# ReLU attention of one stage: from VectorE to block-diagonal matmuls on TensorE

## The chip, the cores and the metric

The kernel runs on one core of one Trainium2 chip. The metric is the device time of one execution in microseconds (us). TensorE is PE in the profile (PEld its weight loads), VectorE DVE, ScalarE ACT, GpSimd POOL, SyncE SP.

## The reference

The whole program is twelve stages of a network over an activation x of 64 sequences with 128 positions and 128 channels (16 heads of 8). Only the first stage changes. It computes, for each position with four keys and four values of its own:

```python
q = (query @ Wq.T + bq) * hd ** (-0.5)
k = key @ Wk.T + bk
v = value @ Wv.T + bv
logits = jnp.einsum('bhld,bhsd->bhls', q, k)
out = jnp.einsum('bhls,bhsd->bhld', jax.nn.relu(logits), v)
rms = jnp.linalg.norm(out, axis=-1, keepdims=True) * 128 ** (-0.5)
out = norm_weight * (out / (rms + 1e-8)) * jax.nn.sigmoid(norm_gate * out)
out = out @ Wo.T + bo
```

Behind it the residual is added and the sum is normalised over the channels (mean and variance). All is in float32.

## The kernel before

x stays in SBUF for the whole program as [position, sequence, channel] (`keep_x`). Each stage is one function with an instruction stream per engine; semaphores set the order between engines, and the order within an engine is the order of the code. A barrier and the clearing of the stage's semaphores (`clear`, on POOL) stand between two stages; the next stage begins with its own loads from HBM.

The stage is `relu_attention`, tag `relu_attn`. Keys and values are projected once. Then 32 slots of two sequences run, written as a loop over pairs of slots with head and tail written out (`over_slots`). A slot copies its x (L2296, POOL), transposes it (L2338), makes queries on PE (L2345), and does all of the attention with positions on the partitions. DVE adds the bias (L2414), multiplies keys by queries (L2416), sums over the 8 channels of a head (L2421) and rectifies (L2423). POOL multiplies by the values (L2302), DVE sums over the four keys (L2429). Gate, mean square and the norm by it follow on DVE (L2432 to L2452), with the power on POOL (L2307) and the sigmoid on ACT (L2390). PE transposes the result (L2352) and projects it (L2357). DVE adds the residual (L2461), takes the moments (L2464, L2468) and normalises (L2479), with the power on POOL (L2312). While slot n attends, slot n-1 is in its gate and residual and slot n-2 in its norm.

## Time and profile before

| | |
|---|---|
| time, median of 3 runs | 8473.0 us (8463.94 to 8473.3) |
| the profiled execution's own time | 8486.1 us |
| its span | 8484.3 us |
| mean granted TensorE clock | 0.916 of full speed |
| PE busy over the span | 84% |
| DVE, ACT, POOL busy over the span | 69%, 52%, 36% |

The span runs from the first to the last instruction of the profiled execution. Busy shares are means over twelve stages with different bounds. TensorE's clock has two levels, 1.2 and 2.4 GHz, which the profile shows as 0.5 and 1.0; a share between them is a mixture.

### The profile page before, as it was taken

How to read it: one execution, taken by the hardware profiler on the slowest of the kernel's cores; microseconds unless marked ns; L12 is line 12 of the kernel's file. 1: busy time of each engine (PE TensorE's matmuls, PEld its weight loads, DVE VectorE, ACT ScalarE, POOL GpSimd, SP SyncE). 2: the span in 40 equal slices, each digit the busy share in tenths (PEclk: the TensorE clock that was granted, in tenths of full speed). 3: DMA queues.
4: the chain of work that ended last, by engine and by line, in shares of the span. 5: the costliest groups of instructions: out<-in, count | busy, mean ns of one | idle time of the engine just before them, and what ended most of it. 6: DMA issues, size and time to landing. Idle time of an engine off the chain costs nothing. (4 is left out here: it accounts for less than half of the span.)

```text
span 8484.3 us, 178541 instructions
## 1 busy us (share of the span) xinstructions
PE 7105.8 (84%) x51734; PEld 4424.0 (52%) x52020; DVE 5814.5 (69%) x13344; ACT 4425.8 (52%) x14985; POOL 3051.6 (36%) x3813
## 2 busy tenths in 40 slices
PE   2389888889999988748999389998997888888895
PEld 1156555566666654425665256664553444444563
DVE  7968577654444447787776556666764888888687
ACT  0057366544333335536776156752223777777662
POOL 3356377630000027773222422231002333333465
PEclk5589899959999999988999689999998999999996
DMA  0000000000000000000000000000000000000000
GB/s 26 0 5 3 6 0 0 2 29 1 1 1 1 1 5 0 0 1 6 0 0 3 7 4 0 0 3 12 0 0 20 0 0 0 0 0 0 4 3 22
DMA packets 47181, 35.04 MB, mean 4 GB/s; under 512 B 26006, under 2 KB 41774, under 8 KB 46329
## 3 DMA queue, kind: packets, MB, share of 16 engines
q1 hardware_dynamic: 46969, 32.34, 1.4%
q8 instruction: 117, 1.92, 0.1%
q14 instruction: 95, 0.78, 0.0%
HBM read 28.13 MB, written 4.19 MB: 4 GB/s over the span
## 5 line engine op out<-in xcount | busy, mean ns | idle before, releaser
L1837 PEld LDWEIGHTS l_moe_y<-l_moe_wd,l_moe_hg 128*128 128x128 f32 x5888 | 729.4, 191 | 334.3 <-DVE l_moe_hg L2017 209.9
L1837 PE MATMUL l_moe_y<-l_moe_wd,l_moe_hg 128*128 128x128 f32 x5888 | 814.9, 281 | 29.2 <-DVE l_moe_hg L2017 23.8
L3234 ACT ACTIVATE l_attn_prob<-l_attn_score,l_attn_negmax 128x128 f32<-128x128 f32 x2048 | 729.1, 382 | 152.0 <-DVE l_attn_negmax L3361 151.7
L1810 PE MATMUL l_moe_u<-l_moe_xT,l_moe_wu 128*128 128x512 f32 x1472 | 761.2, 599 | 13.0 <-issue 12.8
L2017 DVE TENSOR_TENSOR l_moe_hg<-l_moe_h,l_moe_g 128x512 f32<-128x512 f32 x512 | 352.0, 687 | 580.8 <-ACT l_moe_h L1894 575.1
L1894 ACT ACTIVATE l_moe_h<-l_moe_u,l_moe_ub 128x512 f32<-128x512 f32 x576 | 393.8, 686 | 677.7 <-PE l_moe_u L1810 677.5
L499 ACT ACTIVATE l2x_a_prob<-l2x_a_score,l2x_a_negmax 128x128 f32<-128x128 f32 (+1 forms) x2048 | 679.3, 351 | 82.0 <-DVE l2x_a_negmax L617 81.9
L1764 POOL TENSOR_TENSOR l_moe_rstd<-l_moe_rstd,keep_minus_half 128x4 f32<-128x4 f32 x32 | 35.3, 1102 | 1651.6 <-DVE l_moe_rstd L2042 1651.6
L3114 PE MATMUL l_attn_score<-l_attn_kd,l_attn_qk 128*128 128x512 f32 x1024 | 526.0, 595 | 0.0
L3234 ACT ACTIVATION_READ_ACCUMULATOR l_attn_prob<-l_attn_score,l_attn_negmax 128x1 f32 x2048 | 453.0, 221 | 0.0
L342 PE MATMUL l2x_a_score<-l2x_a_kd,l2x_a_qT 128*128 128x512 f32 (+1 forms) x1024 | 439.2, 511 | 0.0
L3361 DVE TENSOR_REDUCE l_attn_negmax<-l_attn_score 128x4 f32<-128x512 f32 x512 | 350.6, 685 | 123.4 <-ACT l_attn_prob L3234 98.9
L499 ACT ACTIVATION_READ_ACCUMULATOR l2x_a_prob<-l2x_a_score,l2x_a_negmax 128x1 f32 x2048 | 434.0, 212 | 0.0
L1466 ACT ACTIVATE l_attn_pT<-l_attn_turned 128x512 f32<-128x512 f32 x384 | 223.7, 617 | 383.1 <-PE l_attn_turned L1324 383.1
L3126 PE MATMUL l_attn_turned<-keep_ident,l_attn_prob 128*128 128x128 f32 x2048 | 335.9, 286 | 104.5 <-ACT l_attn_prob L3234 104.5
L1552 DVE TENSOR_REDUCE l_attn_negmax<-l_attn_score 128x8 f32<-128x1024 f32 x256 | 301.6, 1220 | 168.6 <-PE l_attn_score L1307 95.6
L971 ACT ACTIVATE l_xattn_pT<-l_xattn_turned 77x512 f32<-77x512 f32 x512 | 290.2, 590 | 197.4 <-PE l_xattn_turned L872 197.4
L354 PE MATMUL l2x_a_turned<-keep_ident,l2x_a_prob 128*128 128x128 f32 (+1 forms) x2048 | 338.6, 288 | 8.7 <-ACT l2x_a_prob L499 3.2
L1201 POOL TENSOR_TENSOR l_attn_half<-l_attn_prob 128x1024 f32<-128x1024 f32 x128 | 300.8, 2350 | 111.3 <-issue 87.9
L1337 PE MATMUL l_attn_out<-l_attn_pT,l_attn_vd 128*32 128x128 f32 x4096 | 218.1, 284 | 137.0 <-DVE l_attn_r L1588 77.0
L3126 PEld LDWEIGHTS l_attn_turned<-keep_ident,l_attn_prob 128*128 128x128 f32 x2048 | 214.5, 140 | 216.2 <-ACT l_attn_prob L3234 140.8
L872 PE MATMUL l_xattn_turned<-keep_ident,l_xattn_prob 128*77 128x128 f32 x2048 | 322.6, 292 | 2.3 <-ACT l_xattn_prob L966 0.8
(473 smaller groups left out, 18700.0 us busy)
## 6 DMA issues: line engine op xcount, KB each, us to landing
out<-keep_x SPq DMA_DIRECT2D x1, 4096.0 KB, 15.9
l_xattn_kin<-in_ctxT SPq DMA_DIRECT2D x128, 19.2 KB, 2.0
l_moe_wu<-in_l_moe_wu SPq DMA_DIRECT2D x1, 2304.0 KB
l_moe_wd<-in_l_moe_wd SPq DMA_DIRECT2D x1, 2304.0 KB
l_xattn_cin<-in_ctxT SPq DMA_DIRECT2D x64, 19.2 KB, 2.0
l2x_ctx_c<-in_ctx SPq DMA_DIRECT2D x1, 1232.0 KB
l_compress_wck<-in_l_attn_wck SPq DMA_DIRECT2D x1, 1024.0 KB, 5.0
l_compress_wcv<-in_l_attn_wcv SPq DMA_DIRECT2D x1, 1024.0 KB, 7.0
```

What stands on the lines that cost most here:

```text
L342: mm = pe.matmul(score[c % 2][:, :, 0:keys], qT[p][:, c % chunks, :], kd[0][:, c, :, :], start=True, stop=not causal, skip_group_check=True)
L354: mm = pe.transpose(turned[c % 2][0:keys, j, :], prob[c % 2][:, j, :], ident[:])
L499: e = act.activation(prob[c % 2][:, j, :], logits[:, j, 0:keys], ACT.Exp, bias=negmax[c % 2][:, j:j + 1], accum_out=sums[p][:, head:head + 1])
L872: mm = pe.transpose(turned[c % 2][0:keys, j, :], prob[p][:, 4 * j + c, 0:keys], ident[:])
L1810: pe.matmul(u_b[(p * J + j) % 2][:], wu[:, j, :], xT[p][:], start=True, stop=True).then_inc(sem["up_ready"], 1)
L1837: mm = pe.matmul(y_b[:, s, :], hg[(p * J + j) % 2][:, s * S:(s + 1) * S], wd[:, j, :], start=(j == 0 and s == 0 and not gate_bias), stop=( ...
L1894: i = act.activation(h[(p * J + j) % 2][:], u_b[(p * J + j) % 2][:], func, scale=scale, **(dict(bias=ub[:, j:j + 1]) if bias else {}))
L2017: i = dve.tensor_tensor(hg[(p * J + j) % 2][:], a[:], g_b[k % 2][:], ALU.mult)
L3114: pe.matmul(score[b][:], qk[p][:, 0, :], kd[:, c, :, :], start=True, stop=False, skip_group_check=True)
L3126: mm = pe.transpose(turned[w % 2][:, j, :], prob[w % 2][:, j, :], ident[:])
L3234: i = act.activation(prob[b][:, j, :], score[b][:, j, :], ACT.Exp, bias=negmax[b][:, j:j + 1], accum_out=sums[p][:, b, 4 * j + c:4 * j + c ...
L3361: dve.tensor_reduce(negmax[w % 2][:], score[w % 2][:], AX.X, ALU.max, negate=True)\
```

## The change

The stage is written anew, in phases that each run over all the work, rather than a pipeline of slots.

Setup. 15 loads in place of 12. Keys are projected with channels on the partitions (`kT`, L2327 and L2421). POOL makes from them `kd` (L2298), for each position a block-diagonal weight of 128 channels by 64 (head, key). Values are projected (L2329), repeated by row-tiled matmuls with a 0/1 matrix `rep` (`repeat_values`, L2352) and masked by DVE (`mask_values`, L2496) into `vd`, for each position a weight of 64 (head, key) by 128 channels. DVE folds the norm's weight into Wo.

Queries. 16 groups of four sequences: x is transposed directly (`turn_x`, L2335), ACT copies it (L2427), one matmul of 512 columns makes the queries (L2342). DVE (even groups, L2490) and ACT (odd groups, L2432) add the bias and write into `qs` [channel, position, sequence], so that a write steps over 64 elements. When all x is transposed, POOL adds the output bias to x in place (L2303).

Blocks. Eight blocks of 16 positions: `logits` (L2367), 16 matmuls of 64x64 in two column tiles, for all 64 sequences at once; `rectify` (L2509, DVE); `weigh` (L2380), 16 matmuls in two row tiles. ACT takes the sigmoid (L2447) and the square (L2448), which goes over `qs`; DVE multiplies by the gate into `gT` (L2522).

Sums. `sums_of_squares` (L2388) sums the squares over channels, one matmul for each sequence, with a slice of `qs` as the weights and a column of ones. DVE, POOL (L2306) and DVE again make 1 / (rms + 1e-8), `inv`, for all sequences at once.

Projection. 16 groups: four matmuls with slices of `gT` as weights (`product`, L2398), ACT multiplies by `inv` (`scale`, L2456), POOL adds x (`residual`, L2311), DVE takes the moments (`moments`), POOL the power (`root`, L2315), DVE the shift (`centre`, L2550), ACT normalises (`norm`, L2464).

The core of the new streams (nearly every line of the old function is removed; buffers and most waits are left out):

```diff
         @block.gpsimd
         def _(pool):
...
+            for c in range(4):
+                at = slice(32 * c, 32 * c + 32)
+                shape = [E, 32, HEADS, K]
+                pool.tensor_tensor(kd[:, at], kT[:, at, :].unsqueeze(2).broadcast_to(shape),
+                                   own[:].unsqueeze(1).unsqueeze(3).broadcast_to(shape), ALU.mult)\
+                    .then_inc(sem["kd_ready"], 1)
+            pool.wait_ge(sem["x_turned"], groups)
+            for g in range(groups):
+                pool.tensor_tensor(x[:, 4 * g:4 * g + 4, :], x[:, 4 * g:4 * g + 4, :],
+                                   rows["bo"][:].unsqueeze(1).broadcast_to([S, G, E]), ALU.add).then_inc(sem["bias_added"], 1)
+            pool.wait_ge(sem["inv_step"], 1)
+            pool.tensor_tensor(inv[:], inv[:], half[:].broadcast_to([S, SEQS]), ALU.pow).then_inc(sem["rms_ready"], 1)
+
+            def residual(g):
+                pool.wait_ge(sem["scaled"], g + 1)
+                pool.wait_ge(sem["bias_added"], g + 1)
+                pool.tensor_tensor(r[g % 3][:], r[g % 3][:], x[:, 4 * g:4 * g + 4, :], ALU.add).then_inc(sem["r_ready"], 1)
+
+            def root(g):
+                pool.wait_ge(sem["var_ready"], g + 1)
+                pool.tensor_tensor(rstd[g % 2][:], rstd[g % 2][:], keep["minus_half"][:].broadcast_to([S, G]), ALU.pow)\
+                    .then_inc(sem["rstd_ready"], 1)
+
+            residual(0)
+            for g in range(groups):
+                if g + 1 < groups:
+                    residual(g + 1)
+                root(g)
...
         @block.tensor
         def _(pe):
...
+            def turn_x(g):
+                reach(pe, sem["xT_copied"], g - 1)
                 for s in range(G):
+                    mm = pe.transpose(b[g % 2][:, s, :], x[:, 4 * g + s, :], ident[:])
                 mm.then_inc(sem["x_turned"], 1)
 
+            def queries(g):
+                pe.wait_ge(sem["xT_copied"], g + 1)
+                if g >= 2:
+                    pe.wait_ge(sem["q_odd" if g % 2 else "q_even"], g // 2)
+                pe.matmul(b[2 + g % 2][:], w["wq"][:], xT[g % 2][:], start=True, stop=True).then_inc(sem["q_ready"], 1)
...
+                for c in range(4):
+                    for q in range(4):
+                        rows_at = slice(32 * q, 32 * q + 32)
+                        mm = pe.matmul(b[4 + q][:, c, :], rep[rows_at, c, :], vb[rows_at, j, :], start=True, stop=True,
+                                       tile_position=(32 * q, 0), skip_group_check=True)
...
+                for c in range(8):
+                    for i in range(2):
+                        s = 16 * t + 2 * c + i
+                        mm = pe.matmul(l_b[64 * i:64 * i + 64, c, :], kd[:, s], qs[:, s, :], start=True, stop=True,
+                                       tile_position=(0, 64 * i), skip_group_check=True)
...
+                for c in range(8):
+                    for i in range(2):
+                        o_b = b[4 + 2 * (t % 2) + i][:].rearrange("p a c -> p (a c)").rearrange("p (c n) -> p c n", n=SEQS)
+                        mm = pe.matmul(o_b[:, c, :], vd[64 * i:64 * i + 64, 8 * t + c, :],
+                                       relu[t % 2][64 * i:64 * i + 64, 64 * c:64 * c + 64], start=True, stop=True,
+                                       tile_position=(64 * i, 0), skip_group_check=True)
...
+                for n in range(SEQS):
+                    mm = pe.matmul(b[2][:].rearrange("p a c -> p (a c)")[:, n:n + 1], qs[:, :, n], ones[:],
+                                   start=True, stop=True)
...
+                    mm = pe.matmul(b[4 + g % 4][:, s, :], gT[:, :, 4 * g + s], w["wo"][:], start=True, stop=True)
                 mm.then_inc(sem["y_ready"], 1)
...
+            logits(0)
+            for t in range(T):
+                if t + 1 < T:
+                    logits(t + 1)
+                weigh(t)
+            sums_of_squares()
+            for g in range(groups):
+                product(g)
...
         @block.scalar
         def _(act):
...
+            def odd_queries(g):
+                act.wait_ge(sem["q_ready"], g + 1)
+                act.activation(qs[:, :, 4 * g:4 * g + 4].rearrange("e s n -> e n s"), b[2 + g % 2][:], ACT.Identity,
+                               bias=cols["cq"][:, 0:1]).then_inc(sem["q_odd"], 1)
...
+                act.activation(sig[i][:], o_b, ACT.Sigmoid, scale=cols["gain"][:, 0:1]).then_inc(sem["sig_ready"], 1)
+                act.activation(qs[:, 16 * t + i:16 * t + 16:2, :], o_b, ACT.Square).then_inc(sem["squared"], 1)
...
+            def scale(g):
+                act.wait_ge(sem["y_ready"], g + 1)
+                reach(act, sem["normed"], g - 2)
+                for s in range(G):
+                    i = act.activation(r[g % 3][:, s, :], b[4 + g % 4][:, s, :], ACT.Copy,
+                                       scale=inv[:, 4 * g + s:4 * g + s + 1])
+                i.then_inc(sem["scaled"], 1)
+
+            def norm(g):
+                act.wait_ge(sem["shift_ready"], g + 1)
+                act.wait_ge(sem["rstd_ready"], g + 1)
+                for s in range(G):
+                    i = act.activation(x[:, 4 * g + s, :], r[g % 3][:, s, :], ACT.Identity, bias=shift[g % 2][:, s:s + 1],
+                                       scale=rstd[g % 2][:, s:s + 1])
+                i.then_inc(sem["normed"], 1)
+
+            scale(0)
+            scale(1)
+            for g in range(groups):
+                norm(g)
+                if g + 2 < groups:
+                    scale(g + 2)
...
         @block.vector
         def _(dve):
...
+            dve.wait_ge(sem["sums_ready"], 1)
+            dve.tensor_scalar(inv[:], b[2][:].rearrange("p a c -> p (a c)")[:, 0:SEQS], 1.0 / E, None, ALU.mult)\
+               .then_inc(sem["inv_step"], 1)
+            dve.wait_ge(sem["rms_ready"], 1)
+            dve.tensor_scalar(inv[:], inv[:], 1e-8, None, ALU.add).then_inc(sem["inv_step"], 1)
+            dve.wait_ge(sem["inv_step"], 2)
+            dve.reciprocal(inv[:], inv[:]).then_inc(sem["inv_ready"], 1)
+
+            def moments(g):
+                p = g % 2
+                dve.wait_ge(sem["r_ready"], g + 1)
                 for s in range(G):
+                    i = dve.bn_stats(stats[p][:, s, :], r[g % 3][:, s, :])
+                i.then_inc(sem["stats_ready"], 1)
+                wait_alone(dve, sem["stats_ready"], g + 1, keep["passed"])
+                reach(dve, sem["normed"], g - 1)
                 for s in range(G):
+                    i = dve.bn_aggr(mv[p][:, s, :], stats[p][:, s, :])
+                i.then_inc(sem["mv_ready"], 1)
+                dve.wait_ge(sem["mv_ready"], g + 1)
                 dve.tensor_scalar(rstd[p][:], mv[p][:, :, 1], LN_EPS, None, ALU.add).then_inc(sem["var_ready"], 1)
 
+            def centre(g):
+                p = g % 2
+                dve.wait_ge(sem["rstd_ready"], g + 1)
+                dve.scalar_tensor_tensor(out=shift[p][:], in0=mv[p][:, :, 0], scalar=-1.0, in1=rstd[p][:],
+                                         op0=ALU.mult, op1=ALU.mult).then_inc(sem["shift_ready"], 1)
+
+            for g in range(groups):
+                moments(g)
+                centre(g)
```

On POOL, in the loop before (`ms` is the mean square, `rstd` the variance) the rows of one slot are these:

```order
L2302 TENSOR_TENSOR relu_attn_prod<-relu_attn_v,relu_attn_logit 128x1024
L2307 TENSOR_TENSOR relu_attn_ms<-relu_attn_ms,relu_attn_half 128x2
L2296 COPY relu_attn_xin<-keep_x 128x256
L2312 TENSOR_TENSOR relu_attn_rstd<-relu_attn_rstd,keep_minus_half 128x2
L2317 TENSOR_TENSOR relu_attn_xb<-keep_x,relu_attn_bo 128x256
```

Every one of them stands once per slot. In the changed kernel the same engine has, from the start of the stage to the second group of the projection:

```order
L2298 TENSOR_TENSOR relu_attn_kd<-relu_attn_kT,relu_attn_own 128x2048 x4
L2303 TENSOR_TENSOR keep_x<-keep_x,relu_attn_bo 128x512 x16
L2306 TENSOR_TENSOR relu_attn_inv<-relu_attn_inv,relu_attn_half 128x64
L2311 TENSOR_TENSOR relu_attn_r<-relu_attn_r,keep_x 128x512 x2
L2315 TENSOR_TENSOR relu_attn_rstd<-relu_attn_rstd,keep_minus_half 128x4
L2311 TENSOR_TENSOR relu_attn_r<-relu_attn_r,keep_x 128x512
L2315 TENSOR_TENSOR relu_attn_rstd<-relu_attn_rstd,keep_minus_half 128x4
```

The power of the root mean square has moved out of the slots into a single instruction for all sequences. The power of the norm (L2315) now stands behind the residual of the next group (L2311), and so on to the last group.

On PE, a slot of the loop before (with the loop's register rows):

```order
L2338 MATMUL relu_attn_x_b<-keep_ident,relu_attn_xin 128x128 x2
L66 ISA
L2345 MATMUL relu_attn_q_b<-relu_attn_wq,relu_attn_xT 128x128 x2
L66 REGISTER_ALU
L2352 MATMUL relu_attn_t_b<-keep_ident,relu_attn_on 128x128 x2
L2357 MATMUL relu_attn_y_b<-relu_attn_wo,relu_attn_oT 128x128 x2
```

Transposes and queries of one slot stand ahead of the projection of the slot before it. In the changed kernel the last two blocks, the sums and the projection stand on PE in this order:

```order
L2367 MATMUL relu_attn_b<-relu_attn_qs,relu_attn_kd 64x64 x16
L2380 MATMUL relu_attn_b<-relu_attn_relu,relu_attn_vd 128x64 x16
L2367 MATMUL relu_attn_b<-relu_attn_qs,relu_attn_kd 64x64 x16
L2380 MATMUL relu_attn_b<-relu_attn_relu,relu_attn_vd 128x64 x32
L2388 MATMUL relu_attn_b<-relu_attn_ones,relu_attn_qs 128x1 x64
L2398 MATMUL relu_attn_b<-relu_attn_wo,relu_attn_gT 128x128 x64
```

The projection (L2398) has moved behind all attention, and between them stand the 64 matmuls of one column (L2388).

## Rows read from the trace of the kernel before

**Rows 1.** Timeline of the stage's start and end (start, length, engine, line).

```profile
19.04 0.34 SPq L78 DMA_DIRECT2D relu_attn_wq<-in_relu_attn_wq  x1
...
24.16 0.43 SPq L78 DMA_DIRECT2D relu_attn_valueT<-in_relu_attn_valueT  x1
27.09 0.50 PEld L2330 LDWEIGHTS relu_attn_k_b<-relu_attn_wk,relu_attn_keyT 128*128 128x128 f32 x2 [27.09 <-DMA relu_attn_valueT<-in_relu_attn_valueT]
...
424.99 0.60 DVE L2479 TENSOR_SCALAR keep_x<-relu_attn_r,relu_attn_mv,relu_attn_rstd 128x128 f32<-128x128 f32 x2 [0.82 <-POOL relu_attn_rstd L2324]
428.39 0.33 SPq L78 DMA_DIRECT2D l_xattn_wq<-in_l_xattn_wq  x1
```

**Rows 2.** The stage's long stretch: length; PE, PEld, DVE, ACT, POOL; clock, DMA.

```profile
33.00:428.40 395.40, 121.49 (x384) 77.82 (x384) 363.24 (x736) 39.15 (x97) 145.16 (x160) 0.50 0.00 0
```

**Rows 3.** Costliest groups by line, the stage: busy us, mean ns, idle before.

```profile
L2302 POOL TENSOR_TENSOR relu_attn_prod<-relu_attn_v,relu_attn_logit 128x1024 f32<-128x1024 f32 x32 | 62.8, 1961 | 79.6 <-DVE relu_attn_logit L2423 79.6
L2429 DVE TENSOR_REDUCE relu_attn_o<-relu_attn_prod 128x256 f32<-128x1024 f32 x32 | 60.6, 1895 | 2.1 <-POOL relu_attn_prod L2302 2.1
...
L2421 DVE TENSOR_REDUCE relu_attn_logit<-relu_attn_prod 128x128 f32<-128x1024 f32 x32 | 39.0, 1220 | 1.1
...
L2470 DVE TENSOR_SCALAR relu_attn_rstd<-relu_attn_mv 128x2 f32<-128x2 f32 x32 | 5.4, 169 | 1.1
...
L2403 DVE TENSOR_TENSOR relu_attn_v<-relu_attn_v_b,relu_attn_bv 128x512 f32<-128x512 f32 x2 | 1.3, 681 | 0.0
```

**Rows 4.** Timeline of PE in the compress stage, whose groups look alike.

```profile
6376.94 1.11 PE L2872 MATMUL l_compress_x<-keep_ident,l_compress_xin 128*128 128x128 f32 x4 [15.97 <-DMA l_compress_wcv<-in_l_attn_wcv]
...
6379.71 1.91 PE L2881 MATMUL l_compress_fk<-l_compress_xT,l_compress_wk 128*128 128x512 f32 x2
...
6382.92 0.60 PE L2872 MATMUL l_compress_x<-keep_ident,l_compress_xin 128*128 128x128 f32 x4
6383.35 1.02 PE L2881 MATMUL l_compress_fk<-l_compress_xT,l_compress_wk 128*128 128x512 f32 x2
6384.22 1.02 PE L2881 MATMUL l_compress_fv<-l_compress_xT,l_compress_wv 128*128 128x512 f32 x2
...
6415.01 27.66 PE L2888 MATMUL l_compress_ck<-l_compress_k,l_compress_wck 128*128 128x512 f32 x32
```

**Rows 5.** Timeline of weight loads: at half clock, and at full clock.

```profile
27.47 0.55 PEld L2331 LDWEIGHTS relu_attn_v_b<-relu_attn_wv,relu_attn_valueT 128*128 128x128 f32 x2
...
2212.79 0.97 PEld L1794 LDWEIGHTS l_moe_r<-l_moe_wr,l_moe_xT 128*128 128x128 f32 x8
```

**Rows 6.** Timeline of PE: 32 passes in 32-row tiles.

```profile
1199.86 1.17 PE L1301 MATMUL l_attn_score<-l_attn_kd,l_attn_qT 32*128 32x128 f32 x32
```

**Rows 7.** ACT: groups by line with pointer operands, and two in a row.

```profile
L1894 ACT ACTIVATE l2x_f_h<-l2x_f_u,l2x_f_ub 128x512 f32<-128x512 f32 x64 | 44.0, 687 | 53.3 <-PE l2x_f_u L1810 52.1
...
L2235 ACT ACTIVATE l2x_ctxn<-l2x_ctx_turned,l2x_ctx_aff 64x308 f32<-64x308 f32 x16 | 9.0, 604 | 155.5 <-PE l2x_ctx_turned L2227 155.5
...
L448 ACT ACTIVATE l2x_a_xT<-l2x_a_misc,l2x_a_aff 128x128 f32<-128x128 f32 x5 | 2.3, 466 | 10.0 <-PE l2x_a_misc L291 10.0
...
L942 ACT ACTIVATE l_xattn_qT<-l_xattn_misc,l_xattn_qbs 128x128 f32<-128x128 f32 x64 | 23.5, 367 | 41.8 <-PE l_xattn_misc L854 36.8 <-PE l_xattn_misc L851 3.5 <-PE l_xattn_misc L849 1.5
...
4901.04 1.12 ACT L2235 ACTIVATE l2x_ctxn<-l2x_ctx_turned,l2x_ctx_aff 64x308 f32<-64x308 f32 x2 [0.32 <-PE l2x_ctx_turned L2227]
```

**Rows 8.** POOL: two power lines (min/median/max ns), and a residual's addition by group.

```profile
L2200 POOL TENSOR_TENSOR l2x_ctx_rstd<-l2x_ctx_rstd,keep_minus_half x1: 10516/10516/10516, 4883.8 to 4883.8; 77x64 f32<-77x64 f32 x1
...
L1764 POOL TENSOR_TENSOR l_moe_rstd<-l_moe_rstd,keep_minus_half x32: 1017/1018/1222, 1986.1 to 6363.4; 128x4 f32<-128x4 f32 x32
...
L1755 POOL TENSOR_TENSOR l_moe_xb<-keep_x,l_moe_ob 128x512 f32<-128x512 f32 x5 | 6.3, 1263 | 0.0
```

**Rows 9.** Busy time in compress and the one-head stage, columns as in rows 2.

```profile
6382.40:6415.00 32.60, 32.60 (x118) 16.65 (x117) 10.37 (x15) 17.32 (x29) 7.36 (x12) 1.00 0.00 0
1661.80:1911.00 249.20, 208.51 (x788) 159.60 (x788) 124.04 (x538) 102.89 (x390) 82.66 (x196) 0.50 0.09 26
```

More of the change, by code:

```diff
@@ L2252, in relu_attention @@
         sb, bank, sems = tensors(ctx, nc, tag)
-        w = {n: sb(n, [E, E]) for n in ("wq", "wk", "wv", "wo")}
-        b = {n: sb(n, [S, E]) for n in ("bq", "bk", "bv", "bo", "weight", "gain")}
-        rowsT = {n: sb(n, [E, K, S]) for n in ("keyT", "valueT")}
-        loads = [(t[:], d[f"{tag}_{n}"]) for m in (w, b, rowsT) for n, t in m.items()]
-        kk, vv = sb("k", [S, K, E]), sb("v", [S, G, K, E])
-        half = sb("half", [S, 1])
-        xin = [sb(f"xin{i}", [S, G, E]) for i in range(2)]
@@ L2272, in relu_attention @@
-        r = [sb(f"r{i}", [S, G, E]) for i in range(2)]
-        stats = sb("stats", [S, G, 6])
+        w = {n: sb(n, [E, E]) for n in ("wk", "wv", "wq", "wo")}
+        cols = {n: sb(n, [E, 1]) for n in ("cq", "ck", "weight", "gain")}
+        rows = {n: sb(n, [S, E]) for n in ("bv", "bo", "vm")}
+        keys, values_in = sb("keyT", [E, S, K]), sb("valueT", [E, S, K])
+        own, rep = sb("own", [E, HEADS]), sb("rep", [S, 4, S])
+        loads = [(w["wk"][:], d[tag + "_wk"]), (keys[:], d[tag + "_keyT"]), (cols["ck"][:], d[tag + "_ck"]),
+                 (own[:], d["own"]), (w["wv"][:], d[tag + "_wv"]), (values_in[:], d[tag + "_valueT"]),
+                 (w["wq"][:], d[tag + "_wq"]), (cols["cq"][:], d[tag + "_cq"])]
@@ new lines, in relu_attention @@
+        loads += [(rows[n][:], d[f"{tag}_{n}"]) for n in ("bv", "bo", "vm")]
+        loads += [(rep[:], d[tag + "_rep"]), (w["wo"][:], d[tag + "_wo"])]
+        loads += [(cols[n][:], d[f"{tag}_{n}"]) for n in ("weight", "gain")]
+        kT = sb("kT", [E, S, K])
+        vb = sb("vb", [S, 4, E])
+        kd = sb("kd", [E, S, HEADS, K])
+        vd = sb("vd", [S, S // 2, E])
+        qs = sb("qs", [E, S, SEQS])
+        gT = sb("gT", [E, S, SEQS])
+        xT = [sb(f"xT{i}", [E, G * S]) for i in range(2)]
@@ L2328, in _ @@
             pe.wait_ge(sem["weights"], n_loads)
-            for s in range(K):
-                pe.matmul(k_b[:, s, :], rowsT["keyT"][:, s, :], w["wk"][:], start=True, stop=True)
-                mm = pe.matmul(v_b[:, s, :], rowsT["valueT"][:, s, :], w["wv"][:], start=True, stop=True)
-            mm.then_inc(sem["kv_ready"], 1)
-            def turn_x(n, p):
-                pe.wait_ge(sem["xin_ready"], n + 1)
-                reach(pe, sem["xT_copied"], n)
+            pe.matmul(b[4][:], w["wk"][:], keys[:], start=True, stop=True).then_inc(sem["k_ready"], 1)
@@ L2372, in _ @@
+            turn_x(0)
+            for g in range(groups):
+                if g + 1 < groups:
+                    turn_x(g + 1)
+                queries(g)
+                if g % 3 == 2 and g < 12:
+                    repeat_values(g // 3)
+            logits(0)
[6 more added lines that the diff above has]
+                product(g)
         @block.scalar
@@ L2493, in _ @@
-            over_slots(dve, slot, count)
-            gated_norm(count - 1, 1)
-            norm(count - 2, 0)
-            residual(count - 1, 1)
-            norm(count - 1, 1)
+            dve.tensor_scalar(w["wo"][:], w["wo"][:], cols["weight"][:, 0:1], None, ALU.mult)
+            dve.tensor_scalar(cols["ck"][:], cols["ck"][:], D ** -0.5, None, ALU.mult).then_inc(sem["setup"], 1)
+            dve.wait_ge(sem["v_ready"], 1)
+            dve.tensor_tensor(vb[:], b[5][:], rows["bv"][:].unsqueeze(1).broadcast_to([S, 4, E]), ALU.add)\
+               .then_inc(sem["v_copied"], 1)
@@ new lines, in _, with rectify @@
+            for g in range(groups):
+                if g % 2 == 0:
+                    even_queries(g)
+                if g % 3 == 2 and g < 12:
+                    mask_values(g // 3)
+            def rectify(t):
+                dve.wait_ge(sem["logits_ready"], t + 1)
+                reach(dve, sem["out_ready"], t - 1)
+                dve.tensor_scalar(relu[t % 2][:], b[t % 2][:].rearrange("p a c -> p (a c)"), 0.0, None, ALU.max)\
+                   .then_inc(sem["relu_done"], 1)
+            rectify(0)
```

273 lines of the change are left out of this document (102 added, 171 removed).

## The prediction, as put on record before the changed kernel was run

> **What bounds the kernel now.** I read the stretches first. The changed stage runs from its first load at 19.04 us to the first load of the next stage at 428.39 [rows 1], 409.4 us. Every stage ends at a barrier, so its neighbours are not moved: the change is worth the difference in the length of this stage. In its long stretch VectorE (DVE) is busy 363.2 of 395.4 us, ScalarE 39.2 and GpSimd (POOL) 145.2 [rows 2]. The reader is to see that DVE is the bound and TensorE (PE), at 121.5, is not. Then the groups by line: the products, sums over 8 and 4 elements, gate and norm are DVE's, each slot of two sequences anew. L2429, which reads every 128th element, takes 1895 against 1220 ns for L2421, which reads the same number in a row, and it waits for POOL hardly at all (2.1 us in 32 times) [rows 3]. There are 32 slots, so one costs 395.4 / 32 = 12.4 us [rows 2], nearly all of it DVE's.
>
> **The change, as a sum.** All per-slot DVE work goes. The new stage is a chain of seven parts, each of which ends before the next can (from the order of the waits in the code); I price each with rows.
>
> Loads. 15 instead of 12, issued every (24.16 - 19.04) / 11 = 0.465 us; from the start of the last issue to the first matmul it was 2.93 us [rows 1]. The last issue starts at 19.04 + 14 x 0.465 = 25.55, the first matmul at 28.5. Keys and values: one f32 matmul is two passes; at the low clock a pass over 512 columns takes about 0.86 (L2881, two in 1.91 with their tail) [rows 4], a weight load at most 0.28 (two in 0.55) [rows 5]. 1.9 for keys, 4 x 0.43 for values: 3.6. This part: 13.1.
>
> Queries. Per group of four sequences: four transposes, 0.108 each, and two passes of 0.43, as the compress stage does per group at full clock (6382.92 to 6383.35 and to 6384.22) [rows 4]: 1.30, sixteen times 20.8. Four times `repeat_values`, 32 passes in 32-row tiles: 1.17 for as many of L1301 [rows 6], 4.7 in all. The stage starts at half clock; compress needed until 6382.4 from its first matmul at 6376.94, so I add half of these 5.5 us, 2.7. Draining the last eviction 1.2. Sum 29.5. ACT (one copy and half an eviction per group, at most 0.69 each by L1894 [rows 7]) and DVE (0.68 by L2403, PSUM to SBUF) are hidden behind PE. The eviction writes every 64th element: if that costs as much as L2429's reading, 1.55 times, it is 1.07 per two groups on either engine, still hidden. POOL builds `kd` behind this: four instructions of twice L2302's size, some 3.9 each [rows 3], 15.7 of the 29.5, and then, as it overwrites the x that PE transposes, only after the last transpose adds the output bias, 16 x 1.26 (L1755) [rows 8], beside the next two parts (57 us). Were these covers gone, they would cost up to 16 and 20.
>
> Blocks. Eight blocks of 16 logit and 16 value matmuls. Value matmuls go in pairs of row tiles, two passes: 16 rounds, each as long as a load of 128 weight columns, 0.97 / 8 = 0.12 (L1794, full clock) [rows 5], or 1.17 / 8 = 0.146 of L1301 as the upper end: 2.0 with the hop. The logit matmuls have half as many weight columns: 1.1. So 3.1 to 3.2 a block on PE; ACT has two sigmoids and two squares, 4 x 0.69 less overlap, about 2.5, DVE three passes of 0.68. PE bounds it: 8 x 3.2, filling 2.0, the last squares 2.4. Part: 30.
>
> Sums of squares. 64 f32 matmuls with one moving column, so 128 weight loads of 128 columns, each column 256 bytes from the one before. No row shows a weight load with a stride. The nearest is L2888, which streams 512 columns 64 bytes apart: 27.66 / 32 = 0.86 us a pass at full clock, 1.67 ns a column, where L2881 streams them in a row in half of it [rows 4]. For 128 columns that is 0.214, and a weight load without a stride takes as much at half clock (two in 0.55 with their tail [rows 5]). I take 0.214 at either clock: 27.5. Bounds: 0.12 at full clock if the stride is free, 15; twice 0.214, if clock and stride multiply, 54.8.
>
> Inverse norm. DVE scale, POOL power over 128x64, DVE add and reciprocal. L2200, a power over 77x64, takes 10.52 [rows 8]; the DVE steps 0.17 each by L2470 [rows 3], hops 0.6. Part: 11.7. Nothing hides it: `scale(0)` waits for it, and all of the next part is behind that.
>
> Projection and norm, 16 groups. Here the order of POOL makes a ring: `root(k+1)` stands behind `residual(k+2)`, which waits for `scale(k+2)`, which on ACT stands behind `norm(k)`, which waits for `centre(k)` and `root(k)`. So each group pays norm + scale + residual + root + centre in a row. A norm is four activations with two pointers on 128x128: 466 ns each (L448); L2235 shows that two in a row overlap by 2 x 0.604 - 1.12 = 0.09: 1.60. A scale, one pointer, 367 ns (L942): 1.20 [rows 7]. Residual 1.26 (L1755), root 1.02 (L1764) [rows 8], centre 0.17, hops 0.2 (three; POOL to DVE is 2.1 / 32 = 0.07 in L2429's row [rows 3]). Loop: 5.45, fourteen times 76.3. Up to the end of `root(0)` 5.4 (scale, two residuals, root, hops), after `root(14)` 4.9 (the last moments 1.6, root, centre, norm): 86.6. PE (8 passes, 8 loads a group, 3.4 at half clock), DVE (about 1.7) and the strided weights up to 0.68 a load are hidden in 5.45.
>
> Exit. 425.59 to 428.39 is 2.8 for 27 semaphores [rows 1]; 34 of them 3.1 (estimate).
>
> Sum: 13.1 + 29.5 + 30 + 27.5 + 11.7 + 86.6 + 3.1 = 201.5, against 409.4: 207.9 saved. The profiled execution is 8486.1 (span 8484.3), 13 above the median of the runs shown; it should come to 8278, and the median, 8473.0 - 207.9, to **8265**.
>
> The Trainium skill speaks against one term: TensorE: Matmul & The Clock Gate, "LDWEIGHTS (loading the stationary operand)", prices a weight load by its columns alone, at columns / 1.2 ns, 107 ns for 128 of them, whatever their spacing. By that the sums are 128 x 0.107 = 13.7 and the time 8251. The trace has contiguous loads at 121 ns each, tail included [rows 5], near it, and none with a stride. SBUF — State Buffer, "Door 1: The DMA port swizzle", on the other hand lets every access that enters a new 16-byte line pay; L2888 agrees with that one for the moving side, with twice the time.
>
> **Rivals.**
> A, half rate in the two matmul parts. The one-head stage kept PE busy 208.5 of 249.2 us and stayed at 0.50; compress, busy without a gap, had 1.00 [rows 9]. If the new stage stays at half clock: queries 16 x 2.57 + 4 x 2.35 + 1.2 = 51.7, blocks 54, and 46 us are lost: 8311. If only the tiles of the blocks don't run side by side, 21 more: 8286. For it: the changed stage before ran at 0.50 throughout [rows 2]. Against it: the query part has no wait on PE's path.
> B, clock and stride multiply in the sums (loads of 0.43): 27 more, 8292. For it: they would start right after a drain. Against: a limit of the memory would not change with PE's clock.
> C, strided weight loads cost nothing extra and the clock is full: sums 128 x 0.12 = 15, 12 us less, 8253. For it: in [rows 5] a load goes by its columns and the clock; against it, L2888. It is what the first of the two pages of the Trainium skill would have.
> D, the ring is not closed (ACT alone bounds the last part, 2.8 a group): 52 instead of 86.6, 8231. The order of POOL speaks against it.
> E, not faster. Mechanism: the strided weight load, place: sums and projection. With a price p a load the sums cost 128p, and the projection, 8p a group, outgrows the ring above p = 0.68. 128p - 27.5 + 128p - 87 = 208 gives p = 1.26 us; from there the kernel is not faster, 8473 or more. That is 9.8 ns a column, six times what L2888 shows; the pace of DVE's strided L2429 is 1.85 ns an element.
>
> **How the numbers follow.** Forecast 0.50 (its own range 8250 to 8282), A 0.18, B 0.12, C 0.10, D 0.05, E 0.03; 0.02 is left for a stage between 8320 and 8473. The predicted time is the forecast's. The range 8235 to 8320 takes in A, B and C, and leaves out D, E and the rest, 0.10. 0.2% of 8473, 17 us, is about what a measurement of this kernel tells from no change; every case but E is far beyond it: faster 0.96, same 0.01, slower 0.03.
>
> **What would show it.** Next stage's first load at 220 instead of 428. `relu_attn_b<-...keyT` from 28.5; granted clock near 1.0 from some 6 us after it until the blocks end near 102; 128 weight loads in 27 us; one POOL power of 10.5; after it a root every 5.45 us, with ACT idle about half of each period before `scale` or `norm`. Wrong, if the weight loads of the sums are not near 0.21, if the clock in the query part is 0.5, or if roots come every 3 us.

## The result, and the profile after

The changed kernel takes 8230.2 us (median of 4 runs, 8224.48 to 8233.81), the kernel before, measured beside it, 8471.8 (4 runs, 8463.94 to 8473.3): a ratio of 0.9713 [0.970, 0.9725], 241.6 us less. The forecast was 8265, and 8230 lies 5 us below its range. The profiled execution took 8231.2 us (span 8229.4, granted clock 0.933); against the 8486.1 of before that is 254.9 less.

The changed stage in its phases: length; busy time of PE, PEld, DVE, ACT, POOL; granted clock, DMA share, GB/s. Behind the dots stand four pieces: the end of the blocks' matmuls with the two halves of PE's wait behind them, and the part of the inverse in which the clock is up. The last two rows are the stage behind.

```profile
19.00:28.09 9.09, 0.00 (x1) 0.01 (x1) 0.20 (x5) 0.00 (x0) 0.00 (x0) 1.00 0.53 138
28.09:31.66 3.57, 3.57 (x10) 2.54 (x11) 0.33 (x2) 1.40 (x2) 0.00 (x0) 1.00 0.00 0
31.66:62.10 30.44, 27.83 (x225) 16.74 (x225) 19.21 (x25) 18.83 (x26) 18.50 (x8) 1.00 0.00 1
62.10:89.29 27.19, 24.10 (x512) 22.94 (x512) 15.34 (x23) 18.83 (x33) 15.77 (x13) 0.98 0.01 4
89.29:117.20 27.91, 27.91 (x129) 27.91 (x129) 0.69 (x1) 0.00 (x0) 0.00 (x0) 0.50 0.00 1
117.20:128.95 11.75, 7.11 (x33) 6.92 (x32) 0.97 (x3) 0.00 (x0) 10.55 (x1) 0.65 0.00 0
128.95:211.99 83.04, 25.03 (x96) 21.81 (x96) 24.11 (x160) 42.71 (x128) 35.96 (x32) 0.50 0.00 0
211.99:214.91 2.92, 0.00 (x0) 0.00 (x0) 0.00 (x0) 0.00 (x1) 0.00 (x0) 0.50 0.00 0
...
62.10:86.95 24.85, 24.10 (x512) 22.94 (x512) 14.28 (x22) 16.59 (x29) 15.77 (x13) 1.00 0.02 4
86.95:88.08 1.13, 0.00 (x1) 0.00 (x0) 0.36 (x1) 1.08 (x3) 0.00 (x0) 1.00 0.00 0
88.08:89.29 1.21, 0.00 (x0) 0.00 (x0) 0.69 (x1) 1.16 (x3) 0.00 (x0) 0.50 0.00 0
...
122.30:125.60 3.30, 2.01 (x10) 1.82 (x9) 0.00 (x0) 0.00 (x0) 3.30 (x1) 1.00 0.00 0
...
214.90:241.70 26.80, 9.97 (x40) 6.24 (x41) 8.32 (x11) 5.28 (x11) 4.15 (x7) 0.50 0.07 15
241.70:641.50 399.80, 384.37 (x4188) 248.78 (x4187) 320.92 (x701) 282.10 (x630) 266.83 (x378) 1.00 0.02 3
```

The profile has no record of the clock before 33.5, and the view prints 1.00 there. By the pace of the work PE was at half clock until then: eight transposes at 31.66 take 1.92, four at 34.39 only 0.60.

The timeline of the same kernel at the stage's ends, at two of its transposes, in one block, in its sums, in one period of its projection, and at the turn of a loop far behind it:

```profile
18.99 0.34 SPq L78 DMA_DIRECT2D relu_attn_wk<-in_relu_attn_wk  x1
...
31.66 1.92 PE L2335 MATMUL relu_attn_b<-keep_ident,keep_x 128*128 128x128 f32 x8
...
34.39 0.60 PE L2335 MATMUL relu_attn_b<-keep_ident,keep_x 128*128 128x128 f32 x4
...
78.10 1.15 PE L2367 MATMUL relu_attn_b<-relu_attn_qs,relu_attn_kd 128*64 128x64 f32 x32
79.18 2.00 PE L2380 MATMUL relu_attn_b<-relu_attn_relu,relu_attn_vd 64*128 64x64 f32 x32
...
89.29 27.83 PEld L2388 LDWEIGHTS relu_attn_b<-relu_attn_ones,relu_attn_qs 128*128 128x128 f32 x128 [2.48 <-ACT relu_attn_qs L2448]
...
122.05 2.07 PEld L2398 LDWEIGHTS relu_attn_b<-relu_attn_wo,relu_attn_gT 128*128 128x128 f32 x9
...
169.67 1.02 POOL L2315 TENSOR_TENSOR relu_attn_rstd<-relu_attn_rstd,keep_minus_half 128x4 f32<-128x4 f32 x1
170.72 0.16 DVE L2550 SCALAR_TENSOR_TENSOR relu_attn_shift<-relu_attn_mv,relu_attn_rstd 128x4 f32<-128x4 f32 x1 [3.54 <-POOL relu_attn_rstd L2315]
...
170.93 1.65 ACT L2464 ACTIVATE keep_x<-relu_attn_r,relu_attn_shift,relu_attn_rstd 128x128 f32<-128x128 f32 x4 [2.56 <-DVE relu_attn_shift L2550]
...
172.48 1.11 ACT L2456 ACTIVATE relu_attn_r<-relu_attn_b,relu_attn_inv 128x128 f32<-128x128 f32 x4
...
173.66 1.27 POOL L2311 TENSOR_TENSOR relu_attn_r<-relu_attn_r,keep_x 128x512 f32<-128x512 f32 x1 [2.97 <-ACT relu_attn_r L2456]
174.89 1.02 POOL L2315 TENSOR_TENSOR relu_attn_rstd<-relu_attn_rstd,keep_minus_half 128x4 f32<-128x4 f32 x1
...
214.91 0.33 SPq L78 DMA_DIRECT2D l_xattn_wq<-in_l_xattn_wq  x1
...
1966.67 0.60 PE L1801 MATMUL l_moe_r<-keep_ident,l_moe_parts 128*24 128x128 f32 x4
1967.11 1.02 PE L1810 MATMUL l_moe_u<-l_moe_xT,l_moe_wu 128*128 128x512 f32 x2
```

And its groups by line in the stage, those that the forecast priced from [rows 3, 7, 8]:

```profile
L2464 ACT ACTIVATE keep_x<-relu_attn_r,relu_attn_shift,relu_attn_rstd 128x128 f32<-128x128 f32 x64 | 26.3, 481 | 40.3 <-DVE relu_attn_shift L2550 40.3
...
L2456 ACT ACTIVATE relu_attn_r<-relu_attn_b,relu_attn_inv 128x128 f32<-128x128 f32 x64 | 17.7, 356 | 39.7 <-DVE relu_attn_inv L2531 39.7
...
L2298 POOL TENSOR_TENSOR relu_attn_kd<-relu_attn_kT,relu_attn_own 128x2048 f32<-128x2048 f32 x4 | 14.5, 3667 | 31.9 <-ACT relu_attn_kT L2421 31.9
...
L2432 ACT ACTIVATE relu_attn_qs<-relu_attn_b,relu_attn_cq 128x512 f32<-128x512 f32 x8 | 9.2, 1145 | 3.6 <-PE relu_attn_b L2342 3.6
...
L2490 DVE TENSOR_SCALAR relu_attn_qs<-relu_attn_b,relu_attn_cq 128x512 f32<-128x512 f32 x8 | 8.8, 1094 | 6.5 <-PE relu_attn_b L2342 6.5
```

The reader is to see three things. The stage runs from 18.99 to 214.91, 195.9 us instead of the 409.4 of [rows 1]; DVE, which filled the long stretch in [rows 2], is now never busy for more than two thirds of a phase. In the projection the busiest engine, ACT, is busy for about half (42.7 of 83.0): the roots stand at 169.67 and 174.89, 5.22 apart, and between them each step begins where the one ahead ends, which is the ring of the forecast. And the sums run at half clock from end to end, back to back, with 128 weight loads in 27.83. The clock had fallen at 88.1, while PE waited for the last squares; the first matmul of the sums starts at 89.29.

How the 254.9 us of the two profiled executions divide, each stage measured from its first load to the first load of the next:

| stage | before | after | difference |
|---|---|---|---|
| the changed one | 409.4 | 195.9 | -213.4 |
| the one behind it (`row_attention`, tag `l_xattn`) | 449.3 | 426.6 | -22.8 |
| the first expert stage (`l_moe`) | 1220.2 | 1200.7 | -19.6 |
| the last `l_xattn` | 432.1 | 427.6 | -4.5 |
| all others together | | | +5.5 |

So 41 us come from stages whose code is the same. The experiments had to say which of them belong to the change.

### The profile page after: what moved, and what is told of

It reads as the page before. It is cut to its first block and busy times, and to the rows that moved or that the text cites. A ratio compares the mean times of both kernels' runs of the same rounds, so it can differ in the third digit from the quotient of the medians.

```text
span 8229.4 us, 178658 instructions
## 1 busy us (share of the span) xinstructions
PE 7092.7 (86%) x52622; PEld 4426.1 (54%) x52622; DVE 5514.6 (67%) x12822; ACT 4473.4 (54%) x15074; POOL 2993.4 (36%) x3706
## 5 line engine op out<-in xcount | busy, mean ns | idle before, releaser
L1552 DVE TENSOR_REDUCE l_attn_negmax<-l_attn_score 128x8 f32<-128x1024 f32 x256 | 301.4, 1219 | 164.7 <-PE l_attn_score L1307 92.9
L3093 POOL TENSOR_TENSOR l_attn_later<-l_attn_more,l_attn_before 128x1024 f32<-128x1024 f32 x64 | 185.9, 2904 | 375.7 <-DVE l_attn_more L3379 375.7
```

Source lines behind the costliest of these rows:

```text
L1552: dve.tensor_reduce(negmax[p][:, 8 * b:8 * b + 8], score[:, 8 * b:8 * b + 8, :], AX.X, ALU.max, negate=True).then_inc(sem["max_ready"], 1)
```

## The experiments

In the diffs, `before` and `after` say which kernel is edited.

**Is the 22.8 us of the next stage the change's?** In that stage the clock stands at half for a while and then rises. In `before` it rose 80 us after the stage's start, in the changed kernel 27 us after it. Either what the changed stage did makes it rise sooner, or where in time the stage happens to begin decides it, which differs from execution to execution. Three kernels start the stage some 0.6 us later per extra ACT copy:

```diff
 (after, late3; late1 and late5 have 1 and 5)
+            for t in (xT[0], relu[0], relu[1], sig[0], sig[1])[:3]:
+                act.activation(t[:] if len(t.shape) == 2 else t[:].rearrange("p a c -> p (a c)"), xT[1][:], ACT.Copy)
```

> The changed kernel with one more copy of 512 columns (0.6 us) at the end of the attention stage on ScalarE, so that the next stage starts 0.6 us later and does the same work. Theory P (the next stage is 23 us shorter because the moments at which TensorE's clock can rise fell well on its work): its length depends on the start, so over the three delays it takes values between 426 and 449 us, not all the same. Rival H (the changed stage leaves TensorE in a state from which the clock rises sooner): 426 to 428 us at every delay.

> The same with three copies, 1.6 us later. P: the clock rises at another distance from the start of the next stage than the 27 us of the changed kernel, and the stage is longer by up to 23 us. H: 27 us, 426 to 428 us.

> The same with five copies, 2.6 us later. P: again another distance; at least one of the three delays gives a next stage of more than 432 us. H: 27 us, 426 to 428 us.

They took 8230.0, 8231.3 and 8240.5 us; the stage behind was 430.9, 427.0 and 440.2 us long, with the clock up after 36.7, 27.6 and 58.7 us. That is no steady function of the delay, and two of the three are far from the 27 us that a cause in the changed stage would give every time. A fourth kernel gives PE two filler matmuls of 512 columns at that stage's start, in the kernel before:

```diff
 (before, before_warm)
             scores(0, 0)
+            for _ in range(2):
+                pe.matmul(turned[1][:], ident[:], x[:, 0:4, :], start=True, stop=True)
```

> The kernel before, with two matmuls of 512 columns (their result is not used) put into the next stage's only long wait of TensorE, ahead of its loop; the attention stage is untouched. Both theories: if the 80 us at half clock are the cost, the clock rises within 35 us of the stage's start, the next stage falls from 449 to about 427 us, and the whole from 8472 to 8450. If the clock has no part in it: 449 us or more.

It took 8478.0. The stage was 425.9 long (clock up after 23.3), 23.4 less than in `before`, and yet the kernel was not faster: its expert stage was 1244.0. What settles the question is the same kernels once more:

> The changed kernel, profiled once more. If the moments at which the clock can rise differ from one execution to the next, the next stage (426.6 us in the first profile) takes another time, 426 to 449; the first expert stage stays at 1199 to 1201 us with no long branch. If the kernel alone sets both: 426 to 428.

> The kernel before, profiled once more. The next stage takes 426 to 449 us (449.3 in the first profile) if the moments differ from one execution to the next, 448 to 450 if the kernel sets it; the five long branches of the first expert stage come again, 1215 to 1245 us.

The changed kernel again: 8241.8, the kernel before again: 8474.8. The stretches of the stage at half clock and behind, of the kernel before in its first profile and then of the changed kernel in its second (columns as above; those of the changed kernel's first profile are the last two there):

```profile
428.40:508.00 79.60, 62.80 (x370) 38.81 (x371) 33.56 (x60) 28.64 (x62) 26.06 (x38) 0.50 0.03 7
508.00:877.70 369.70, 354.05 (x3857) 229.33 (x3857) 296.30 (x652) 258.80 (x580) 244.80 (x346) 0.99 0.02 3
```

```profile
214.50:283.80 69.30, 52.71 (x307) 32.76 (x307) 28.82 (x49) 24.14 (x52) 21.83 (x32) 0.50 0.03 7
283.80:658.90 375.10, 359.86 (x3922) 232.88 (x3920) 300.95 (x663) 263.67 (x589) 249.48 (x352) 1.00 0.02 3
```

Without any edit the changed kernel's stage was 444.4 this time (clock up after 69 us, not 27), and that of the kernel before 428.2 instead of 449.3. Both kernels show a long stage and a short one, so this part of the difference is the luck of two profiles. It is not the change's. In the 14 profiles without filler the rise lies at only a few places, and the length goes with it: 26.8 to 27.9 us after the start (stage 426.6 to 428.2), near 36.6 (431), 58.7 (440), 69.3 (444.4) and 80.0 (449.3). What picks the place was not found.

Does the filler at least make the rise steady? It was added, three matmuls of it, to the changed kernel and to the faster version below.

> The changed kernel with the same three matmuls: the next stage takes 423 to 430 us, the clock rises within 30 us of its start. Rival: anywhere from 426 to 449.

> The same with three matmuls of 512 columns (not used) in TensorE's long wait ahead of the loop of the next stage. If what that stage's time hangs on is where the clock rises: it rises before the loop in every execution, the stage takes 423 to 430 us, and the runs lie closer together, their median 0 to 12 us below ring4_timed. If the clock is not it: no difference, or the 3 us more that the matmuls take.

The stage was 427.2 and 426.1, so all three kernels with filler were at 427.2 or less; of the 14 profiles without it 5 were. In all three the clock rose 22.9 to 25.2 us after the start, earlier than in any of the 14. In time it bought nothing that shows: the faster version took 8197.2 with filler (5 runs, 8189.8 to 8198.1; ratio 0.9665 [0.965, 0.9679]) and 8196.5 without (8193.6 to 8218.3). Only the spread is narrower. Whether the filler fixes the rise is not settled by this.

**Is the 19.6 us of the expert stage the change's?** That stage loops over pairs of slots; by the trace's records a turn is 1,657 instructions of PE, weight loads and the sequencer's own among them. In `before` PE pauses at each of the loop's five turns. The rows are the timeline at one of them, the DMA queues over all five, and what the loop's first line waited for over the whole span (us, times, PE and PEld counted apart):

```profile
2199.68 0.60 PE L1801 MATMUL l_moe_r<-keep_ident,l_moe_parts 128*24 128x128 f32 x4
2202.80 0.69 PE L1810 MATMUL l_moe_u<-l_moe_xT,l_moe_wu 128*128 128x512 f32 x1 [2.52 <-issue]
```

```profile
q8 instruction: 37, 0.61, 0.4%
q14 instruction: 20, 0.16, 0.1%
```

```profile
  issue: 32.8, 24
```

PE waits 2.52 us for nothing but its own issue. The branch record of PE's sequencer there lasts 3.6 us, and the five of them 3.4 to 3.8 each, 18.1 in all; over the five turns 37 packets of instructions of 0.61 MB / 37 = 16.5 KB arrive in queue 8. In the changed kernel the same turn (1966.67 and 1967.11 above) has no gap, its branch takes 0.2 us, and over the same five turns its queues moved

```profile
DMA packets 0, 0.00 MB, mean 0 GB/s; under 512 B 0, under 2 KB 0, under 8 KB 0
```

Two theories: the place of the loop in PE's instruction stream decides, which the changed stage shifts; or the new stage leaves something else behind that spares the pauses. So the stream was shifted and nothing else: ten matmuls of one element in `before` (two passes, each with its load: 40 instructions) where PE waits for loads anyway, and 56 of them (224 instructions) in the changed kernel, beside the projection.

```diff
 (before, before_pad)
         def _(pe):
+            for _ in range(10):
+                pe.matmul(t_b[0:1, 0, 0:1], ident[:, 0:1], ident[:, 0:1], start=True, stop=True)
 (after, after_pad)
                 product(g)
+            for _ in range(56):
+                pe.matmul(b[0][0:1, 0, 0:1], ones[:], ones[:], start=True, stop=True)
```

> The kernel before with ten matmuls of one element (not used) on TensorE ahead of the first wait for loads, where it is idle: nothing else changes, but all of TensorE's later code stands 40 instructions further on. Theory C (the 20 us by which the first expert stage is shorter behind the change come from where the code of its loop stands: before, each turn of that loop waits 3.4 to 3.9 us for its code): the five long branches are gone, the instruction queue moves about 80 packets and not 117, and the expert stage takes about 1200 us, 20 less than in the kernel before. Rival L (it is the luck of TensorE's clock): 117 packets, five long branches and 1220 us or more.

> The changed kernel with 56 matmuls of one element (not used) on TensorE behind the projection, where it is idle; the code behind them moves on by 224 instructions. C: five branches of 3.4 to 3.9 us come back in the first expert stage, about 117 packets, and that stage takes 1220 to 1245 us. L: 79 packets and 1199 to 1201 us.

The shifted kernel before took 8455.6 (8477.4 for the unshifted one on that chip): its branches are short (0.2), its queue 8 moved nothing over the five turns (queue 14 moved 23 packets, so that one does not go with the pauses), and the stage is 1204.2. The shifted changed kernel took 8278.0: the pauses are there, 3.45 to 3.77 each, and the stage is 1243.0. The same two views of it:

```profile
q8 instruction: 35, 0.57, 0.4%
```

```profile
  issue: 33.1, 24
```

The first theory holds: a shift takes the pauses from the one kernel and gives them to the other. Not every shift does: by the traces `before_warm` (8 instructions) keeps the pauses, and `after_warm` (12) and `sums_block`, below (258), stay without. Which places pause is not known. What they cost: without pauses the stage was 1199 to 1204 in all 13 such profiles, with them 1220.2, 1227.5 (`before`, twice), 1243.0 and 1244.0 (`after_pad`, `before_warm`). The pauses alone are 18; the rest is clock, since in these four the stage spent 42.6, 63.5, 85.9 and 90.3 us at half clock against 35 to 43. Half of what exceeds 39, added to the 18, gives 20, 30, 42 and 44 (an estimate), as measured within 3.

The Trainium skill, Runtime: NRT & Kernel Launch, "Instruction fetch mechanics", says that an engine's instructions stream through a store of its own, filled in 16 KiB blocks, and that a taken branch whose target is not in the current window of two blocks waits for a fetch. The packets of 16.5 KB agree. It also gives PE's store 2048 instructions. A loop of 1,657 fits in that and not in two blocks of 256, so by the one figure no turn should pause and by the other every turn (an estimate from the page's figures). The runs show neither: it depends on where the loop lies.

**What does a weight load cost, the stride or the clock?** The sums ran at half clock, where 0.214 could come from the clock alone and say nothing of the stride. One kernel takes as weights of each matmul 128 neighbouring elements, two positions of all sequences, instead of every 64th; it sums other elements than the reference does.

```diff
 (after, sums_contig)
-                    mm = pe.matmul(b[2][:].rearrange("p a c -> p (a c)")[:, n:n + 1], qs[:, :, n], ones[:],
+                    mm = pe.matmul(b[2][:].rearrange("p a c -> p (a c)")[:, n:n + 1], qs[:, 2 * n:2 * n + 2, :], ones[:],
```

> The changed kernel with the weights of the 64 sums of squares taken as 128 elements in a row, so it sums other elements than it should; the count of instructions is the same. Theory H (at half clock a load of 128 columns takes 0.21 to 0.22 us with and without the stride): 27 to 28 us for the sums, stage 195 to 197. Rival S (the stride is what the sums pay): about 14 us, stage 182.

It took 8229.7, and its weight loads (timeline)

```profile
89.05 27.38 PEld L2388 LDWEIGHTS relu_attn_b<-relu_attn_ones,relu_attn_qs 128*128 128x128 f32 x128 [2.48 <-ACT relu_attn_qs L2448]
```

go from 27.83 to 27.38: 0.214 each, against 0.217 with the stride. At half clock the stride costs next to nothing; the clock alone sets the pace. At full clock it is otherwise. The changed kernel's first loads of the projection, also strided, run while the clock is 1.00 (122.30 to 125.60): nine in 2.07 from 122.05 on (the row above), one starting 0.22 after the other, twice the 0.12 of contiguous loads at that clock [rows 5]. So clock and stride do not multiply; the slower of the two counts. The rule for LDWEIGHTS that the forecast weighed (the Trainium skill, TensorE: Matmul & The Clock Gate, "LDWEIGHTS (loading the stationary operand)"), 107 ns for 128 columns whatever their spacing, does not hold for these nine.

**Can the sums be hidden?** Another kernel makes them block by block behind `weigh` of the next block, with contiguous weights and a transpose of the result at the end:

```diff
 (after, sums_block)
...
+            def sums_of_squares(t):
+                pe.wait_ge(sem["squared"], 2 * (t + 1))
+                for s in range(16 * t, 16 * t + 16):
+                    mm = pe.matmul(b[2][0:SEQS, 0, s:s + 1], qs[:, s, :], ones[:], start=True, stop=True)
                 mm.then_inc(sem["sums_ready"], 1)
...
                 weigh(t)
-            sums_of_squares()
+                if t:
+                    sums_of_squares(t - 1)
+            sums_of_squares(T - 1)
+            turn_sums()
```

> The changed kernel with the sums of squares moved into the blocks: for each position one matmul whose weights are its 64 sequences, which stand in a row, behind the value matmuls of the next block, and one transpose of the 64x128 sums at the end. Theory (contiguous loads of 64 columns at full clock cost about 0.055 us): 32 loads add 1.8 us to each block of 3.0, the 27.8 us of sums are gone, one transpose and one copy add about 1: stage 196 - 27.8 + 14 + 1 = 183 us. Rival (so much work of one column lets the clock fall): blocks of 9 us, stage 215 us or more.

I had expected a gain, and it lost: the stage takes 205.4, 9.5 more than in the changed kernel. (The one execution took 8255.2, 25 more, but its next stage had one of the long lengths, 444.4.) Its windows and its timeline of PE in the blocks:

```profile
62.50:72.00 9.50, 9.43 (x213) 9.19 (x215) 4.06 (x6) 5.60 (x9) 9.50 (x8) 1.00 0.01 3
72.00:130.00 58.00, 57.62 (x578) 56.12 (x573) 12.96 (x20) 13.46 (x24) 9.21 (x7) 0.50 0.01 2
```

```profile
69.53 1.97 PE L2389 MATMUL relu_attn_b<-relu_attn_ones,relu_attn_qs 128*64 128x1 f32 x31
...
94.23 3.46 PE L2389 MATMUL relu_attn_b<-relu_attn_ones,relu_attn_qs 128*64 128x1 f32 x31
...
99.54 3.68 PE L2381 MATMUL relu_attn_b<-relu_attn_relu,relu_attn_vd 64*128 64x64 f32 x32
103.15 3.04 PE L2389 MATMUL relu_attn_b<-relu_attn_ones,relu_attn_qs 128*64 128x1 f32 x27
```

PE is busy without a gap, and still the clock falls at 72.0, soon after the first one-column matmuls, and stays at half. A block takes 103.15 - 94.23 = 8.92 instead of the 3.0 of the changed kernel (78.10 to about 81.1), and not only by the one-column matmuls: the value matmuls of a block go from 2.00 to 3.68. The work was moved beside work that runs at half clock from then on.

**Is the ring the bound of the projection?** A fourth buffer for `r` and a new order on ACT let `scale` run three groups ahead, so that `norm(k)` no longer stands between a `scale` and the `residual` that `root` stands behind:

```diff
 (after, ring4)
-        r = [sb(f"r{i}", [S, G, E]) for i in range(3)]
+        r = [sb(f"r{i}", [S, G, E]) for i in range(4)]
...
-                reach(act, sem["normed"], g - 2)
+                reach(act, sem["normed"], g - 3)
...
+            scale(2)
             for g in range(groups):
                 norm(g)
-                if g + 2 < groups:
-                    scale(g + 2)
+                if g + 3 < groups:
+                    scale(g + 3)
```

> The changed kernel with four buffers for the residual and ScalarE's scale three groups ahead of its norm, so that POOL's power of one group no longer waits for the norm of the group before. Theory R (the projection part is a ring of norm, scale, residual, power and centre, 5.22 us a group): ScalarE becomes the bound, 1.65 + 1.11 = 2.8 us a group, and the attention stage falls from 196 to about 160 us. Rival (TensorE's strided products at half clock or POOL bound it): 3.5 us a group or more, stage 172 us or more.

> The kernel with the opened ring of ring4, timed. Stage 164 to 166 us; the whole 31 us below the change: 8199, between 8190 and 8206; the next stage anywhere from 426 to 449 us.

One execution took 8193.5, with the stage 164.7 long. The median is 8196.5 (5 runs, 8193.6 to 8218.3) against 8473.3 for the kernel before: 0.9674 [0.9657, 0.9691], some 34 less than the change. Its timeline of ACT and the window of the projection:

```profile
144.16 1.65 ACT L2464 ACTIVATE keep_x<-relu_attn_r,relu_attn_shift,relu_attn_rstd 128x128 f32<-128x128 f32 x4
145.71 1.11 ACT L2456 ACTIVATE relu_attn_r<-relu_attn_b,relu_attn_inv 128x128 f32<-128x128 f32 x4
146.97 1.65 ACT L2464 ACTIVATE keep_x<-relu_attn_r,relu_attn_shift,relu_attn_rstd 128x128 f32<-128x128 f32 x4
```

```profile
128.90:180.70 51.80, 24.67 (x96) 21.74 (x96) 26.54 (x161) 42.58 (x128) 36.56 (x32) 0.53 0.00 1
```

The norms come 2.81 apart with no wait in front of them (each is followed by a scale of 1.11), the projection takes 51.8 instead of 83.0, and ACT, with the same 42.6 us of work, is now its bound. It is the fastest of the versions that were run. Both edits together,

> Both together, the ring opened (four buffers, scale three groups ahead) and the sums in the blocks: stage 165 - 13 = 152 us, the whole about 8181 us against 8230 of the change and 8472 of before. If the clock falls in the blocks: 8210 or more.

took 8200.5 (5 runs, 8197.5 to 8213.8; 0.9682 [0.9668, 0.9697]), with a stage of 169.2: the sums by blocks take back part of the ring's gain here as well.

## Why the prediction was wrong

The sum over the stage was right within 6 us: 201.5 forecast, 195.9 measured.

| term | forecast | measured |
|---|---|---|
| loads, keys and values | 13.1 | 12.7 |
| queries | 29.5 | 30.4 |
| blocks | 30 | 27.2 |
| sums of squares | 27.5 | 27.9 |
| inverse | 11.7 | 11.75 |
| projection and norm | 86.6 | 83.0 |
| exit | 3.1 | 2.9 |

- The order of the bound: DVE's work went and PE, then the ring, set the stage, as said. That the ring is closed is shown by the roots at 5.22 and by `ring4`, whose one more buffer, with the order on ACT that it allows, takes off 31 us. The forecast had 5.45: a scale measured 1.11 (not 1.20), and the hops next to nothing (not 0.2).
- The covers held. `kd` took 14.5 of POOL and the strided evictions 1.09 on DVE and 1.15 on ACT (estimate 1.07), beside PE in the queries.
- The sums: the size is right, and so is the forecast's "at either clock": the stride sets 0.22 at full clock, as L2888 suggested, and half clock alone 0.214. What set it here was half clock, which the forecast had left open. The clock fell at 88.1 in PE's wait for the squares, before the sums began, and did not rise in the 27.9 us in which they kept PE busy without a gap.
- Rival A fell (queries from 33.5 on, and the blocks, at 1.00), B fell (0.217, not 0.43), C fell (no full clock in the sums, and a strided load at full clock is not free), E fell. Rival D's time, 8231, is the measured one, but by chance: its mechanism, an open ring, was not there, and where it was made the time is 8196.

The step that failed is this sentence of the prediction: "Every stage ends at a barrier, so its neighbours are not moved: the change is worth the difference in the length of this stage." The barrier keeps the neighbours' work in its order. It does not keep their place in PE's instruction stream, and the first expert stage of the kernel before paid five pauses for instructions that the changed kernel, by where its loop now lies, does not. Between the executions profiled twice that is (1220.2 + 1227.5) / 2 - (1200.7 + 1199.2) / 2 = 23.9 us. Without these 23.9 the changed kernel would have come to some 8254, inside the forecast's range (an estimate). With the 213.4 of the stage they make 237.3, inside the interval of the measured gain (8471.8 times 0.0275 to 0.030, 233 to 254). The profiled difference of 254.9 has the luck of the next stage's clock on top, 22.8 in the first pair of profiles and the other way, -16.2, in the second. The 4.5 us of the last `l_xattn` are luck of the same kind: that stage was 423 to 432 long with either first stage (432.0 in `after_pad`, 423.2 in `before_warm`).

A second neighbour is moved, the other way and by less. The last stage (tag `l_linear`) took 142.8 to 143.1 in the four profiles with the old first stage and 145.2 to 146.3 in the 13 with the new one, some 3 us more. One of its additions on DVE, the same code in either kernel, shows it (kernel before, then changed kernel):

```profile
L2803 DVE TENSOR_TENSOR l_linear_r<-l_linear_y,l_linear_xb 128x128 f32<-128x128 f32 x64 | 21.5, 336 | 2.2
...
L2861 DVE TENSOR_TENSOR l_linear_r<-l_linear_y,l_linear_xb 128x128 f32<-128x128 f32 x64 | 27.2, 424 | 2.2
```

That takes the account from 237.3 to about 234, still inside the interval; some 7 of the 241.6 are not accounted for.

What stays open: why the last stage's addition is slower was not followed up, nor were the small differences of the other stages. How far the pauses' cost varies between runs was seen in four profiles only, and whether the filler fixes the clock's rise is unsettled.

## What to carry to other kernels

Where a change alters how many instructions an engine has, look at the loops behind it for pauses at their turns ("issue" before the first instruction, packets in the instruction queue): a shift by 40 instructions was worth some 20 us here and one by 224 cost 42, with next to no change in the work. Profile each kernel twice before a difference in an unchanged stage is put down to the change. And when phases replace a pipeline, look for the ring through buffers and the order on each engine before anything is made faster: one more buffer and the order that it allows were worth as much as an eighth of the whole change.

## What the runs showed of the hardware that was not expected

- PE that is busy without a gap can still lose its clock, or not get it back. In `sums_block` the granted clock fell from 1.00 to 0.50 at 72.0, 2.5 us after the first one-column matmul, with PE busy 9.43 of the 9.50 us before. In the changed kernel it had fallen in a wait at 88.1 and stayed at 0.50 through 27.9 us of one-column matmuls without a gap.
- At half clock a weight load of 128 columns takes 0.214 in a row and 0.217 at a stride of 64 elements; at full clock about 0.12 and 0.22.
- A loop of 1,657 PE instructions paused 3.3 to 3.9 us (over four profiles) at its five turns or at none, depending on where it lies in the stream.
- One and the same kernel kept the clock of one stage at half for 27 us in one execution and for 69 in another; that alone moves the time by 18 us (426.6 and 444.4).
